# Splitting the expert weights at their use on ScalarE and VectorE, instead of ahead into a split copy in DRAM

## The chip, the cores and the metric

The kernel runs on one core of a Trainium2 chip. The metric is device microseconds of one execution, the median of several runs. Of the core's engines TensorE (PE) multiplies, ScalarE (ACT) computes functions and copies, VectorE (DVE) and GpSimd (POOL) do elementwise work, and SyncE (SP) only issues DMAs; ACT's and POOL's queues issue DMAs too.

## What is computed

One layer of an audio tower on x of shape (8, 750, 256): a context projection, attention with 16 heads, and a mixture of four experts of which each token takes two. The expert weights, w1 (4, 256, 1024) and w2 (4, 1024, 256), are what the change is about.

```python
h = _L0_tok_ref(x, L0_tok_W, L0_tok_b)                      # 8 batches of 744 tokens, 256 wide
h = h + _L0_attn_ref(_layernorm(h, axis=-1), Wk, Wq, Wv, Wp, bp)
h = h + _L0_ffn_ref(_layernorm(h, axis=-1), w1, b1, w2, b2, wr, br)
...
def _L0_ffn_ref(x, w1, b1, w2, b2, wr, br):
    logits = xf @ wr + br
    topk_vals, topk_idx = jax.lax.top_k(logits, K)
    gates = jax.nn.softmax(topk_vals, axis=-1)
    h = jax.nn.gelu(jnp.einsum('nd,edh->enh', xf, w1) + b1[:, None, :], approximate=False)
    y = jnp.einsum('enh,ehd->end', h, w2) + b2[:, None, :]
    c = jnp.einsum('eh,ehd->ed', jax.nn.gelu(b1, approximate=False), w2) + b2
    c_sum = c.sum(axis=0)
...
    out = jnp.einsum('nk,nkd->nd', gates, y_sel - c_sel + c_sum[None, None, :])
```

## The kernel before

Products that must be exact to float32 are made of two parts. A float32 operand is split into a top part, rounded to TensorE's format (`fp32r`), and the rest, and three matmuls per chunk (top by top, top by rest, rest by top) are added up. Whoever makes a split copies the operand to the top part first and then subtracts that from the operand.

The kernel writes an order of events by hand and runs the same order through one function per engine; an engine emits code for the events that concern it. `body_events` gives a batch of attention 104 slots (4 groups of heads with 26 score steps each). In each slot stands one event `st`: TensorE's scores (line 1447) into one of two banks `stb`, and ScalarE's exponential of them into `prob` (line 867). Beside it stand about one event `mx` for the row maxima of a later group: TensorE's scores (line 1428) into one of two banks `mxb`, VectorE's maximum (line 1065 or 1068). Beside the slots `put` places everything else: `x`, `tok`, `norm`, `turn`, `qk` for the next batch, `v`, `pv`, `fold` (DMAs by SP, lines 580 and 583), `recip` (VectorE, line 1094, which waits for the folds), `proj`, `gate`, `count`, `place`, `scatter` for the batch before. After each group the maxima are turned, negated (`mx_neg`, VectorE) and stored by SP into the stack `qst` (line 599), where the next group's first score step needs them. The last batch has no next batch beside it: no `x`, `tok`, `qk`, and its maxima end at about slot 65. VectorE's `early_table` stands at its slot 58.

The expert weights are handled in that order too. `w_all` holds w1 and w2 of four experts, eight blocks of 128 x 2048. In each batch four pieces of 128 x 512 are taken: `wload` (ScalarE's queue loads `wraw`, line 912), `wsplit` (GpSimd copies to `whi`, line 729, and subtracts to `wlo`, line 731), `wstore` (ScalarE's queue waits for `wlo` and stores both parts in `ws` in DRAM, line 916). In the first seven batches their slots are 2, 10, 13 and so on; in the last they end at slot 41. In the last batch SP then loads w2 of all experts, both parts, into `w2p` (`w2_load`, line 611, eight times 2 x 512 KB), ScalarE loads small constants (`small_load`, slot 50), and SP loads w1 of the first tile, both parts, 2 MB, into `w1s[0]` (`early_load`, line 618).

`ending` gives the order of the experts' stage: 34 tiles of 384 rows, each of one expert whose number is read from a table, with eight steps each. In a step TensorE makes `l1` of this step (6 matmuls, line 1524), ScalarE its GELU into `hf` (line 974), VectorE the split of it into `hp` (lines 1301 and 1303); TensorE makes `l2` two steps behind (9 matmuls, line 1540). At steps 3 and 5 the rows of the next tile are turned (`flip`), at step 1 VectorE adds the output `yo` (line 1315), and GpSimd gathers, adds and scatters `acc` (lines 780 to 789). SP's `feed` (line 643) loads the next but one tile's w1, both parts, at step 7 when all of the tile before it is done, and `fetch` (line 654) its rows behind it; the fetch of tile 4 waits until the output of tile 0 is stored. Beside tile 0 and tile 1 stands the last batch's end: `proj`, `norm2`, `gate`, `count` (TensorE's line 1416 waits for `rowsum`), `place`, `table`, `scatter`.

## Time and profile before

| | |
|---|---|
| median of 3 runs | 1689.45 us (1686.09 to 1692.04) |
| the profiled execution | 1681.01 us, span 1679.3 us |
| mean granted TensorE clock | 0.948 |
| busy, share of the span | PE 90%, DVE 63%, ACT 44%, POOL 50% |
| idle before the exponentials (line 867) | 368.9 us of ACT, 351.0 of it for TensorE |
| HBM read and written | 173.92 MB and 75.29 MB |

The span runs from the first to the last instruction, the execution's time has 1.7 us more around it. Busy shares are averages over stages with different limits: until about 96 us the weights and the first batch are prepared, until 1013 us run the eight batches of attention, and until the end the experts. A row of the timeline is a start, a duration, an engine (with a q for its queue alone), a line, an operation, what it writes and reads, a count, and in brackets how long the engine was idle ahead of it and what ended that.

### The profile page before, as it was taken

Reading aid. Unit: us, or ns where it says so; the run is one execution under the profiler, and the core shown is the slowest. Engines: PE = TensorE matmul, PEld = TensorE weight load, DVE = VectorE, ACT = ScalarE, POOL = GpSimd, SP = SyncE. Lnnn points to the kernel's source line nnn. Section 1 sums busy time; section 2 is a strip of 40 time slices with the busy share of each in tenths; the row PEclk is TensorE's granted clock in tenths of the full one; section 3 lists DMA queues with packets and bytes.
Section 4 is the critical chain, followed back from the end, with each engine's and each line's share of the span. In section 5 each row is a group of like instructions: output and inputs, shape, how many; then the busy total and the mean of one; then the engine's idle time right before and its main releaser. Section 6 shows DMA issues by size and latency. Waiting matters only on the chain.

```text
span 1679.3 us, 33288 instructions
## 1 busy us (share of the span) xinstructions
PE 1505.8 (90%) x10648; PEld 1177.2 (70%) x10648; DVE 1060.4 (63%) x3397; ACT 747.0 (44%) x1560; POOL 831.7 (50%) x928
## 2 busy tenths in 40 slices
PE   6698998997998988989988878899999999999997
PEld 5475575564664754755745426889999999999997
DVE  2466777686677687677776732755565555555553
ACT  1126645554565455456455541433333333333332
POOL 5315436646446457457364351355645444444444
PEclk9679999998998999999999878999999999999999
DMA  3613636636536456457266872555564554564560
GB/s 112 159 50 111 146 105 167 158 102 167 135 112 166 126 145 161 125 150 165 80 171 163 243 214 93 172 167 188 190 211 169 175 199 168 171 211 155 168 207 30
DMA packets 167548, 256.24 MB, mean 153 GB/s; under 512 B 31060, under 2 KB 98574, under 8 KB 167376
## 3 DMA queue, kind: packets, MB, share of 16 engines
q1 hardware_dynamic: 108816, 166.66, 34.4%
q10 hardware_dynamic: 34944, 50.34, 10.0%
q0 software_dynamic: 23616, 37.12, 7.8%
q8 instruction: 87, 1.43, 0.4%
q14 instruction: 85, 0.70, 0.1%
HBM read 173.92 MB, written 75.29 MB: 148 GB/s over the span
## 4 chain that ended last, share of the span: by engine, by line
PE 61%; issue 12%; DVE 12%; DMA 5%; ACT 4%; SPq 3%; POOL 3%; ACTq 0%; DVEq 0%; POOLq 0%
PE yb L1540 14%; PE l1b L1524 14%; PE pab L1360 9%; PE pvb L1472 7%; PE mxb L1428 6%; PE stb L1447 5%; DVE unused L1065 4%; DMA qst<-negp 2%; PE pab L1408 1%; SPq L599 1%; PE rb L1489 1%; ACT parts L941 1%; ACT hf L974 1%; POOL xs L708 1%; ACT prob L867 1%
## 5 line engine op out<-in xcount | busy, mean ns | idle before, releaser
L867 ACT ACTIVATE prob<-stb 124x496 f32<-124x496 f32 (+2 forms) x832 | 398.9, 505 | 368.9 <-PE stb L1447 351.0
L1065 DVE CUSTOM_DVE_ANT_0 unused<-mxb,mask_row 124x372 bf16<-124x372 f32 (+4 forms) x768 | 350.9, 484 | 79.4 <-PE mxb L1428 76.5
L1428 PE MATMUL mxb<-kst,qst 96*124 96x372 bf16 (+4 forms) x1024 | 312.2, 337 | 80.2 <-DVE mxp L1065 56.7
L1540 PE MATMUL yb<-w2p,hp 128*128 x2448 | 333.7, 281 | 12.1 <-DVE yo L1315 12.1
L1524 PE MATMUL l1b<-x2T,w1s 128*128 128x384 f32 x1632 | 338.8, 343 | 1.2 <-DVE x2T L1269 1.2
L1447 PE MATMUL stb<-qst,kst 99*124 99x372 bf16 (+4 forms) x1024 | 306.9, 333 | 32.8 <-ACT prob L867 18.5
L1540 PEld LDWEIGHTS yb<-w2p,hp 128*128 128x128 f32 x2448 | 319.3, 189 | 22.7 <-issue 22.6
L974 ACT ACTIVATE hf<-l1b,b1c 128x384 f32<-128x384 f32 x272 | 158.1, 581 | 344.6 <-PE l1b L1524 337.8
L1524 PEld LDWEIGHTS l1b<-x2T,w1s 128*128 128x128 f32 x1632 | 276.6, 190 | 1.5 <-DVE x2T L1269 1.4
L1428 PEld LDWEIGHTS mxb<-kst,qst 96*124 96x124 bf16 x1024 | 136.8, 142 | 168.0 <-DVE mxp L1065 105.2
L1301 DVE CAST hp<-hf 128x384 fp32r<-128x384 f32 x272 | 106.2, 391 | 230.5 <-ACT hf L974 225.1
L719 POOL TENSOR_SCALAR_AFFINE_SELECT prob<-prob 124x496 f32<-124x496 f32 x192 | 118.0, 623 | 268.9 <-ACT prob L867 267.8
L1447 PEld LDWEIGHTS stb<-qst,kst 99*124 99x124 bf16 x1024 | 133.4, 140 | 163.3 <-ACT prob L867 86.8
L708 POOL DMA_INDIRECT xs<-xrow,place x96 | 132.4, 1380 | 120.2 <-issue 120.2
L1472 PE MATMUL pvb<-prob,vaug 124*17 124x372 f32 (+2 forms) x2304 | 188.8, 444 | 2.9 <-POOL prob L719 2.9
L1303 DVE TENSOR_TENSOR hp<-hf,hp 128x384 fp32r<-128x384 f32 x272 | 164.0, 603 | 9.4
L780 POOL DMA_INDIRECT acc<-out,xg x102 | 105.8, 1037 | 110.2 <-DMA out<-acc,xg 89.1
L1068 DVE TENSOR_REDUCE mxp<-mxb 124x1 f32<-124x372 f32 (+1 forms) x256 | 129.9, 508 | 45.9 <-PE mxb L1428 42.7
L786 POOL TENSOR_TENSOR acc<-acc,yo 128x256 f32<-128x256 f32 x102 | 84.4, 847 | 146.6 <-DVE yo L1315 118.5
L789 POOL DMA_INDIRECT out<-acc,xg x102 | 104.4, 1024 | 26.3 <-issue 20.7
L1360 PE MATMUL pab<-tokw,xp 128*124 128x260 f32 x864 | 117.2, 291 | 0.0
L1360 PEld LDWEIGHTS pab<-tokw,xp 128*124 128x124 f32 x864 | 109.2, 187 | 1.1
(182 smaller groups left out, 1492.7 us busy)
## 6 DMA issues: line engine op xcount, KB each, us to landing
w1s<-ws SPq DMA_DIRECT2D x34, 2048.0 KB, 8.8
qk_s<-parts SPq DMA_DIRECT2D x64, 279.0 KB, 3.6
xg<-xs SPq DMA_DIRECT2D x34, 396.0 KB, 8.2
kst<-qk_s SPq DMA_DIRECT2D x32, 279.0 KB, 3.8
qst<-qk_s SPq DMA_DIRECT2D x32, 279.0 KB, 5.3
wraw<-in_w_all ACTq DMA_DIRECT2D x32, 256.0 KB, 4.1
ws<-whi ACTq DMA_DIRECT2D x32, 256.0 KB
ws<-wlo ACTq DMA_DIRECT2D x32, 256.0 KB
```

What stands on the lines that cost most here:

```text
L708: pool.indirect_dma_start(out=xs, out_offset=bass.IndirectOffsetOnAxis(ap=place[:, k, i:i + 1].bitcast(u32), axis=0), in_=xrow[:, i, :], i ...
L867: act.activation(dst, src, ACT.Exp, scale=DH ** -0.5).then_inc(exp_done, 1)
L974: act.activation(hf[:, n % HFB, :], l1b[n % L1B][:, 0:TILE], ACT.Gelu, bias=b1c[:, bass.ds(owners[t] * NM + m, 1)]).then_inc(gelu_done, 1)
L1065: done = dve.tensor_tensor_reduce(out=unused[:, n % 2, e * w:(e + 1) * w], in0=src, in1=mask_row[:, T - w:T], scale=1.0, scalar=-3.0e38, o ...
L1068: done = dve.tensor_reduce(top, src, AX.X, ALU.max)
L1303: dve.tensor_tensor(hp[1][:, n % HPB, :], hf[:, n % HFB, :], hp[0][:, n % HPB, :].bitcast(fp32), ALU.subtract).then_inc(h_split, 1)
L1360: done = nc.tensor.matmul(out, lhs[x][c], rhs[w][c], start=(n == 0), stop=(n == len(steps) - 1))
L1428: done = nc.tensor.matmul(out, qst[g % NG][0:ROWS, h + e, TT * i:TT * i + TT], kst[g % NG][0:ROWS, h + e, k0:k0 + w], start=True, stop=True)
L1447: done = nc.tensor.matmul(out, kst[g][:, h, TT * j:TT * j + TT], qst[g][:, h, q0:q0 + w], start=True, stop=True)
L1472: done = nc.tensor.matmul(pvb[2 * DH * h:2 * DH * h + DH + 1, s, q0 - s * HALF:q1 - s * HALF], vaug[:, j, HG * (g % NG) + h, :], p, start= ...
L1524: done = nc.tensor.matmul(l1b[n % L1B][:, 0:TILE], w1s[t % 2][:, w, c, 128 * m:128 * m + 128], x2T[x][:, t % 2, c, :], start=(k == 0), sto ...
L1540: done = nc.tensor.matmul(yb[i][:, 0:D], hp[x][:, n % HPB, 128 * i:128 * i + 128], w2p[w][:, bass.ds(owners[t], 1), m, :], start=(m == 0 a ...
```

## The change

The pieces, their split by GpSimd and the copy `ws` in DRAM are gone. Weights are loaded as they are, into `w1raw` (two buffers of 128 x 2 x 1024), and split in SBUF. For w2, ScalarE copies a block of 128 x 4 x 256 to the top part and VectorE subtracts, nine slots behind the load, in the last batch; its raw blocks share the memory of `w1raw[0]`, so a load from the third on waits for the split two before it. For w1, a tile's weights are split in four parts of 256 columns: parts 0 to 2 at steps 4, 6 and 7 of the tile before, part 3 at step 2 of the tile itself. `feed` moves from step 7 to step 2 and waits for splits, not for matmuls. `small_load` moves from slot 50 to 79, and the memory of some buffers is ordered anew.

```diff
-    for n, (load, split, store) in enumerate(((2, 10, 13), (19, 26, 29), (47, 57, 62), (67, 76, 98))):
-        if last:
-            load, split, store = ((2, 8, 11), (14, 19, 21), (24, 29, 31), (34, 39, 41))[n]
-        put(load, "wload", n)
-        put(split, "wsplit", n)
-        put(store, "wstore", n)
...
         for m, s in enumerate(W2_SLOT):
             put(s, "w2_load", m)
+            put(s + 9, "w2_split", m)
         put(30, "early_consts", 0)
         put(58, "early_table", 0)
-        put(50, "small_load", 0)
+        put(79, "small_load", 0)
         put(74, "early_load", 0)
         put(86, "early_load", 1)
+        for q in range(W1PARTS - 1):
+            put(92 + 3 * q, "w1_split", (0, q))
...
+W1PARTS = 4
+W1COLS = H // W1PARTS
...
-W2_SLOT = (20, 25, 30, 35, 46, 51, 56, 61)
+W2_SLOT = (22, 27, 32, 37, 43, 49, 55, 61)
...
+            if t + 1 < NTL and s in (4, 6, 7):
+                yield "expert", "w1_split", (t + 1, (4, 6, 7).index(s))
+            if s == 2:
+                yield "expert", "w1_split", (t, 3)
                 if t + 2 < NTL:
                     yield "expert", "feed", t + 2
+            if s == NM - 1:
                 if FIRST <= t + 3 < NTL:
                     yield "expert", "fetch", t + 3
...
+        w1raw = [keep("w1raw0", [128, KC, H])]
+        w2raw = [w1raw[0][:, p, :].rearrange("p (e d) -> p e d", e=NE) for p in range(2)]
...
-                        sp.wait_ge(wsplit_stored, ((NB - 1) * 4 + n // 2 + 1) * 32)
-                        for w in range(2):
-                            sp.dma_start(w2p[w][:, :, n, :].bitcast(fp32),
-                                         ws[NE:2 * NE, :, w, D * n:D * n + D].rearrange("e p d -> p e d")).then_inc(w2_loaded[n], 16)
+                        if n >= 2:
+                            sp.wait_ge(w2_split, n - 1)
+                        sp.dma_start(w2raw[n % 2][:, :, :],
+                                     wall[NE:2 * NE, :, D * n:D * n + D].rearrange("e p d -> p e d")).then_inc(w2_loaded[n], 16)
...
                     if t == 1:
                         sp.wait_ge(pv_full, NB * (NG * NT))
                     else:
-                        sp.wait_ge(l1_full, (t - 1) * NM)
+                        sp.wait_ge(w1_split, (t - 1) * W1PARTS)
                     e = owner_of(sp, t)
-                    sp.dma_start(w1s[t % 2][:, :, :, :].bitcast(fp32).rearrange("p w c d -> p (w c d)"),
-                                 ws[bass.ds(e, 1)].rearrange("o p w d -> (o p) (w d)"), max_dma_last_dim=W1RUN).then_inc(w1_loaded[t % 2], 16)
+                    sp.dma_start(w1raw[t % 2][:, :, :].rearrange("p c d -> p (c d)"),
+                                 wall[bass.ds(e, 1)].rearrange("o p d -> (o p) d"), max_dma_last_dim=W1RUN).then_inc(w1_loaded[t % 2], 16)
...
-                        pool.tensor_copy(whi[:, :], wraw[:, :]).then_inc(whi_ready, 1)
-                        pool.wait_ge(whi_ready, b * 4 + n + 1)
-                        pool.tensor_tensor(wlo[:, :], wraw[:, :], whi[:, :].bitcast(fp32), ALU.subtract).then_inc(wlo_ready, 1)
...
+            def w1_top_part(t, q):
+                if q == 0:
+                    if t == 1:
+                        act.wait_ge(proj_full, NB * NT)
+                    if t >= 2:
+                        act.wait_ge(l1_full, (t - 1) * NM)
+                    act.wait_ge(w1_loaded[t % 2], 16 * (t // 2 + 1))
+                cut = slice(W1COLS * q, W1COLS * q + W1COLS)
+                act.activation(w1s[t % 2][:, 0, :, cut], w1raw[t % 2][:, :, cut], ACT.Copy).then_inc(w1_top, 1)
...
-                        act.dma_start(wraw[:, :], wall[b, :, 512 * n:512 * n + 512]).then_inc(wraw_loaded, 16)
-                    if kind == "wstore":
-                        act.wait_ge(wlo_ready, b * 4 + n + 1)
-                        for w, half in enumerate((whi, wlo)):
-                            act.dma_start(ws[b, :, w, 512 * n:512 * n + 512], half[:, :].bitcast(fp32)).then_inc(wsplit_stored, 16)
+                    if kind == "w2_split":
+                        act.wait_ge(w2_loaded[n], 16)
+                        act.activation(w2p[0][:, :, n, :], w2raw[n % 2][:, :, :], ACT.Copy).then_inc(w2_top, 1)
...
+            def w1_split_part(t, q):
+                dve.wait_ge(w1_top, t * W1PARTS + q + 1)
+                cut = slice(W1COLS * q, W1COLS * q + W1COLS)
+                dve.tensor_tensor(w1s[t % 2][:, 1, :, cut], w1raw[t % 2][:, :, cut], w1s[t % 2][:, 0, :, cut].bitcast(fp32),
+                                  ALU.subtract).then_inc(w1_split, 1)
...
+                    if kind == "w2_split":
+                        dve.wait_ge(w2_top, n + 1)
+                        dve.tensor_tensor(w2p[1][:, :, n, :], w2raw[n % 2][:, :, :], w2p[0][:, :, n, :].bitcast(fp32),
+                                          ALU.subtract).then_inc(w2_split, 1)
...
-                        pe.wait_ge(w1_loaded[t % 2], 16 * (t // 2 + 1))
+                    if m % (NM // W1PARTS) == 0:
+                        pe.wait_ge(w1_split, t * W1PARTS + m // (NM // W1PARTS) + 1)
```

On ScalarE in the last batch, around slots 39 to 43, there stood before (`prob` is an exponential, `xrow` the normalized rows, `out<-res` a store):

```order
L867 ACTIVATE prob1<-stb0 124x310
L886 ACTIVATE xrow<-res,shift2,rstd2 124x256
L867 ACTIVATE prob1<-stb1 124x310
L916 DMA ws<-whi 128x512
L916 DMA ws<-wlo 128x512
L867 ACTIVATE prob2<-stb0 124x496
L886 ACTIVATE xrow<-res,shift2,rstd2 124x256
L907 DMA out<-res 112x6x256
```

and now:

```order
L871 ACTIVATE prob1<-stb0 124x310
L890 ACTIVATE xrow<-res,shift2,rstd2 124x256
L871 ACTIVATE prob1<-stb1 124x310
L914 ACTIVATE w2p0<-w1raw0 128x4x256
L871 ACTIVATE prob2<-stb0 124x496
L890 ACTIVATE xrow<-res,shift2,rstd2 124x256
L911 DMA out<-res 112x6x256
```

Two issues ahead of the exponential of `prob2` have become a copy of 1024 elements per partition.

On VectorE in the last batch, around slot 36, there stood before (`mxp` is a maximum, `mv2` and `veps2` belong to the norm of the batch before):

```order
L1065 ISA unused,mxp<-mxb0,mask_row 124x372
L1065 ISA mxp 124x1
L1105 BN_AGGR mv2<-stats2 124x2 x6
L1107 TENSOR_SCALAR shift2<-mv2 124x6
L1108 TENSOR_SCALAR veps2<-mv2 124x6
L1065 ISA unused,mxp<-mxb1,mask_row 124x372
L1065 ISA mxp 124x1
```

and now:

```order
L1079 ISA unused,mxp<-mxb0,mask_row 124x372
L1079 ISA mxp 124x1
L1119 BN_AGGR mv2<-stats2 124x2 x6
L1121 TENSOR_SCALAR shift2<-mv2 124x6
L1122 TENSOR_SCALAR veps2<-mv2 124x6
L1050 TENSOR_TENSOR w2p1<-w1raw0,w2p0 128x4x256
L1079 ISA unused,mxp<-mxb1,mask_row 124x372
L1079 ISA mxp 124x1
```

A subtraction of 1024 elements has come in ahead of the next maximum.

On ScalarE in a tile of the experts, steps 3 to 6, there stood before (`hf` is a GELU, `x2T0` the turned rows' top part; an ISA row sets the GELU's bias):

```order
L974 ACTIVATE hf<-l1b0,b1c 128x384
L989 ACTIVATE x2T0<-rb 128x384
L974 ISA
L974 ACTIVATE hf<-l1b1,b1c 128x384
L974 ISA
L974 ACTIVATE hf<-l1b2,b1c 128x384
L989 ACTIVATE x2T0<-rb 128x384
L974 ISA
L974 ACTIVATE hf<-l1b0,b1c 128x384
```

and now:

```order
L976 ACTIVATE hf<-l1b1,b1c 128x384
L991 ACTIVATE x2T0<-rb 128x384
L976 ISA
L976 ACTIVATE hf<-l1b2,b1c 128x384
L848 ACTIVATE w1s0<-w1raw0 128x2x256
L976 ISA
L976 ACTIVATE hf<-l1b0,b1c 128x384
L991 ACTIVATE x2T0<-rb 128x384
L976 ISA
L976 ACTIVATE hf<-l1b1,b1c 128x384
L848 ACTIVATE w1s0<-w1raw0 128x2x256
```

Copies of 512 elements stand behind the GELUs of steps 4 and 6.

## Rows read from the trace of the kernel before

**Rows 1.** Busy by stretch: us; PE, PEld, DVE, ACT, POOL busy; clock; DMA share; GB/s
```profile
439.70:556.10 116.40, 104.95 (x779) 68.00 (x777) 86.10 (x323) 63.44 (x140) 64.32 (x74) 0.96 0.55 141
...
936.90:967.50 30.60, 24.72 (x151) 11.59 (x149) 21.85 (x102) 16.99 (x36) 7.42 (x11) 0.83 0.89 286
...
980.80:1012.50 31.70, 26.54 (x155) 9.19 (x157) 1.93 (x5) 16.54 (x36) 17.41 (x19) 0.68 0.63 177
1290.00:1490.00 200.00, 196.56 (x1397) 193.05 (x1396) 113.18 (x244) 75.68 (x144) 95.03 (x99) 1.00 0.55 183
```

**Rows 2.** TensorE's waits, 96 to 903 us: total, times, longest
```profile
PE mxb L1428 <- DVE mxp L1065: 44.6, 78, 1.7
...
PE stb L1447 <- DMA qst<-negp: 10.3, 9, 4.4
...
PE pvb L1472 <- POOL prob L719: 0.8, 1, 0.8
```

**Rows 3.** Groups of instructions by line: busy us, mean ns, idle before
```profile
L731 POOL TENSOR_TENSOR wlo<-wraw,whi 128x512 fp32r<-128x512 f32 x32 | 40.7, 1272 | 2.7
...
L729 POOL CAST whi<-wraw 128x512 fp32r<-128x512 f32 x32 | 19.6, 613 | 3.3 <-DMA wraw<-in_w_all 3.2
```

**Rows 4.** The pieces' DMA issues, by tile: shortest, median and longest ns
```profile
L912 ACTq DMA_DIRECT2D wraw<-in_w_all x32: 338/346/383, 97.0 to 939.7; - x32
...
L916 ACTq DMA_DIRECT2D ws<-whi x32: 338/344/402, 110.9 to 947.5; - x32
L916 ACTq DMA_DIRECT2D ws<-wlo x32: 448/452/517, 111.3 to 947.9; - x32
```

**Rows 5.** Timeline, batch 4, slot 67
```profile
523.62 0.35 ACTq L912 DMA_DIRECT2D wraw<-in_w_all  x1
...
523.97 0.42 PE L1447 MATMUL stb<-qst,kst 99*124 99x496 bf16 x1 [0.24 <-ACT prob L867]
```

**Rows 6.** Timeline, last batch, slots 10 to 13
```profile
916.23 0.92 DVE L1094 RECIPROCAL invs<-sums 48x124 f32<-48x124 f32 x1 [3.74 <-issue]
...
917.61 0.67 PE L1428 MATMUL mxb<-kst,qst 96*124 96x248 bf16 x2 [2.70 <-DVE mxp L1065]
```

**Rows 7.** Timeline, last batch, slots 42 and 43
```profile
949.06 0.67 PE L1447 MATMUL stb<-qst,kst 99*124 99x496 bf16 x1 [1.90 <-ACT prob L867]
...
950.87 0.67 PE L1447 MATMUL stb<-qst,kst 99*124 99x496 bf16 x1 [0.63 <-ACT prob L867]
```

**Rows 8.** Timeline, last batch, slots 58 to 61: the early table's first step, and TensorE
```profile
968.58 0.15 DVE L1192 TENSOR_TENSOR cnt<-base,ecap 1x4 f32<-1x4 f32 x1
...
972.58 0.57 PE L1428 MATMUL mxb<-kst,qst 96*124 96x372 bf16 x1 [3.36 <-DVE mxp L1065]
```

**Rows 9.** Groups by line: copies on ScalarE and a subtraction on VectorE
```profile
L923 ACT ACTIVATE spare<-pvb 128x744 f32<-128x744 f32 x32 | 25.2, 789 | 1.4 <-PE pvb L1472 1.4
...
L842 ACT ACTIVATE qkvw<-prob 128x1536 fp32r<-128x1536 f32 x1 | 1.5, 1467 | 0.0
...
L1292 DVE TENSOR_TENSOR dall<-b2row,crow 128x1024 f32<-128x1024 f32 x1 | 1.2, 1219 | 0.0
```

**Rows 10.** Timeline, VectorE, a steady tile, steps 2 to 5
```profile
1455.86 0.98 DVE L1303 TENSOR_TENSOR hp<-hf,hp 128x384 fp32r<-128x384 f32 x1
...
1458.13 0.36 DVE L1301 CAST hp<-hf 128x384 fp32r<-128x384 f32 x1 [1.29 <-ACT hf L974]
...
1458.52 0.56 DVE L1303 TENSOR_TENSOR hp<-hf,hp 128x384 fp32r<-128x384 f32 x1
...
1462.67 0.36 DVE L1301 CAST hp<-hf 128x384 fp32r<-128x384 f32 x1 [0.67 <-ACT hf L974]
```

**Rows 11.** TensorE's waits, 1010 to 1110 us (first row), 1110 to 1640 us (others)
```profile
PE pab L1416 <- DVE rowsum L1150: 2.2, 1, 2.2
...
PE yb L1540 <- DVE yo L1315: 9.8, 29, 0.7
PE rb L1489 <- DMA xg<-xs: 2.8, 1, 2.8
```

44 lines of the change are left out of this document (20 added, 24 removed).

## Prediction

> **What bounds the kernel now.** I read the busy time by stretch first, then who TensorE waits for, then the timeline where a wait is long. [rows 1] gives four stretches. In batch 4 of 8 TensorE is busy 104.95 of 116.40 us and VectorE 86.10. In the experts' steady stretch TensorE is busy 196.56 of 200 us at full granted clock, ScalarE 75.68 and VectorE 113.18: TensorE alone is the bound there, and the others have room. In the last batch, from 936.9 to 967.5 us, TensorE is busy 24.72 of 30.60 us, VectorE 21.85, the granted clock is 0.83, and after 980.8 us it is 0.68. So three stages have three limits, and the change touches each differently.
>
> In the first seven attention batches (96 to 903 us) TensorE's long waits are for VectorE's row maxima, 44.6 us, and for the DMA of the negated maxima, 10.3 us; for GpSimd it waits once, 0.8 us [rows 2]. I count a batch's time in "slots", one score step `st` (one exponential) each, 104 per batch.
>
> **Term A, what is removed from the first seven batches.** A piece costs GpSimd 0.613 + 1.272 = 1.885 us [rows 3], so 28 pieces are 52.8 us. TensorE waits 0.8 us for GpSimd in that whole stretch, so this is worth nothing; VectorE hides it. ScalarE's queue issues three DMAs per piece, 0.346 + 0.344 + 0.452 = 1.14 us [rows 4], 32 us for 28 pieces. ScalarE is busy 63.44 of 116.40 us [rows 1], and I find one place per batch where TensorE then waits: slot 67, the issue at 523.62 us, wait 0.24 us [rows 5]; 7 x 0.24 = 1.7 us. At slot 62 two issues stand ahead of the exact split of a q/k piece for which VectorE waits; an estimate of 0.2 us, 7 x 0.2 = 1.4. The load of slot 2 shares the engines with the folds that VectorE waits for at slot 10; that wait is 3.74 us in the last batch [rows 6] and much the same before; the load moves 256 KB, a tenth of a us of gain each, 0.7. One of the nine waits for the negated maxima is 4.4 us long, the other eight are 0.74 on average [rows 2]; the long one comes right after a piece's load of slot 67. Half of the 3.6 us excess is 1.8. Sum: -5.6 us. Bounds: 0 (all of it hidden, as the 52.8 us of GpSimd are) and -12 (the whole excess, 3.6, and a quarter of the 32 us of issues passed on to TensorE, 8).
>
> **Term B, the last batch.** Removed: TensorE's waits of 1.90 and 0.63 us at slots 42 and 43 [rows 7], where ScalarE stands behind GpSimd's split and then issues the stores: -2.5. Removed too: two stores of 256 KB that share the DMA engines with the folds of slot 10, behind which TensorE waits 2.70 us [rows 6]; I take -0.5. Together -3.0.
>
> Added: eight w2 pieces, ScalarE's copy of 1024 elements and VectorE's subtraction. The copy lies between 789 ns for 744 elements and 1467 ns for 1536 [rows 9], so 1.03 us; the subtraction is 1.22 us, the row with 1024 elements [rows 9]. VectorE's subtraction waits for the copy, and ScalarE begins it after the exponential of the same slot, when VectorE is about done with its maximum: 0.4 to 0.7 us of waiting. Behind the waiting VectorE stand the next maxima, and TensorE has two buffers for them. Six pieces (slots 31, 36, 41, 46, 52, 58) fall while maxima are still made. Lower bound: VectorE's 21.85 us [rows 1] plus 6 x (1.22 + 0.4) = 31.6 us, against a stretch of 30.6 - 2.5 = 28.1: +3.5. Upper bound: each hold passes on whole, 6 x (1.22 + 0.7) = +11.5. The nearest precedent is the early table at slot 58: VectorE begins its small steps at 968.58 us and TensorE gets its maximum at 972.58, 4.0 us later, of which the maximum itself is 0.7; TensorE waits 3.36 us [rows 8], so the whole hold, and that is the upper end; against it, VectorE is idle a quarter of this stretch. I take +7. The pieces of slots 64 and 70 hold ScalarE alone (maxima end at slot 65): 1.03 less what it idles, 2 x 0.4 = +0.8. The three w1 parts at slots 92, 95 and 98 are copies of 512 elements, an estimate of 0.6 us from the same two rows, where ScalarE is busy 16.54 of 31.70 us [rows 1]: 3 x 0.33 = +1.0. VectorE is idle there. The 1.1 us of `small_load` issues move from slot 50 to 79, ScalarE loaded in both: 0. TensorE's granted clock is 0.83 where the new holds come; a tenth less over its 24.7 busy us is 3 us; I take half, +1.5, bounds 0 and 6. The loads themselves are half the bytes of before, and land ahead of the copies nine slots on. Sum of B: -3.0 + 7 + 0.8 + 1.0 + 1.5 = +7.3; bounds +2.3 and +17.
>
> **Term C, tile 0 of the experts.** VectorE works without a pause through its first five steps, and TensorE waits 2.2 us for `rowsum` [rows 11]. Ahead of it now come part 3 of tile 0 (step 2, half behind GpSimd's `rstd2`) and part 0 of tile 1 (step 4). A subtraction of 512 elements is 0.69 us, an estimate between 0.56 for 384 [rows 10] and 1.22 for 1024: 0.5 + 0.7 = +1.2; bounds 0 and +3.
>
> **Term D, the queue of SP.** `feed` now comes at step 2, and each stands behind the previous `fetch`. For tile 4 that fetch waits for the output of tile 0, and TensorE then waits 2.8 us for its rows [rows 11]. The weights of tile 4 are issued right behind it and are needed on ScalarE one step later, not at the next tile: ScalarE's GELUs stand behind that wait. +0.8; bounds -2 (less traffic, earlier landings) and +3.
>
> **Term E, the other tiles.** Each gets 4 x 0.6 us on ScalarE and 4 x 0.69 on VectorE in a tile of 18.0 us (126 matmuls, of 1397 in 200 us [rows 1]). Behind VectorE's last work of step 2 are 1.29 us of idle time, behind step 4's 0.67 [rows 10], and TensorE waits in this stretch for `yo` only, 9.8 us over 29 tiles, never for a split GELU [rows 11]. The subtraction of step 4 is thus 0.02 us longer than its gap. Weights are ready a tile ahead except part 3, which is ready at step 2 for step 6. So 0. If the cover were gone, every 0.1 us would cost 3.3.
>
> **Sum.** -5.6 + 7.3 + 1.2 + 0.8 = +3.7 us. The profiled execution took 1681.01 us, 8.4 below the median of the three runs, 1689.45; on its own scale the changed kernel takes 1684.7, on the median's 1693.2. I give 1693.
>
> **A rule weighed.** VectorE's subtraction of step 2 takes 0.98 us beside GpSimd's addition and 0.56 at step 3 without it [rows 10]. By the Trainium skill, SBUF — State Buffer, "Who interferes with whom", a VectorE instruction with two SBUF inputs and a GpSimd instruction that reads SBUF exclude each other for a whole instruction. The rows agree with it. It is a rival below, since the change puts 144 such subtractions on VectorE; without it the sum is +3.7, with it at the eight long ones +7.1.
>
> **The rivals.**
> *The holds pass on whole (slower).* The mechanism is term B's upper end: VectorE stands for the copy, TensorE for VectorE, and the clock falls in the gaps. A -5.6; B -3.0 + 11.5 + 0.8 + 1.0 + 4 for the clock; C and D +2.8: +11.5, 1701. It decides from about 1 us passed on per piece. For it: [rows 8]. Against it: VectorE's idle quarter.
> *The copy's traffic was worth more, and the holds hide (faster).* 25 MB of pieces and half of the experts' weight traffic go; A at -9, B at its lower end of +2.3, C and D 0: -6.7, and so 1683. For it: the unprofiled runs are 5 to 11 us above the profiled one, so something varies with the load. Against it: TensorE's few waits for a DMA.
> *Every tile pays (slower).* If the GELU's split comes late by 0.5 us in 33 tiles, +16.5 on top of the forecast: 1710. Against it: [rows 11].
> *GpSimd and VectorE exclude each other at the new places (slower).* 0.42 us [rows 10] on each of the eight w2 pieces, +3.4: 1697. GpSimd is busy only part of that stretch.
>
> **Chances.** About 0.3%, 5 us, is what a measurement of this kernel can tell from no change: 1684.4 to 1694.5 is "same". Forecast 0.37; holds pass on whole 0.27; more given back 0.23; every tile pays 0.07; exclusion 0.06. So faster 0.23, same 0.37, slower 0.40. The likeliest single case is the forecast, at the upper edge of "same", though more of the chance is on the slower side. The range, 1681 to 1706, leaves out the rival of the tiles and the outer ends of the two next to it.
>
> **What would show it.** Right: batches 1 to 6 shorter by 0.5 to 1 us each; in the last batch waits of 1 to 1.5 us for VectorE behind the w2 pieces, and no wait for `wlo`; the steady tile still 18.0 us. Wrong: a tile that is longer by a tenth of a us or more; ScalarE standing for a load of weights; batches shorter by 2 us or more each; w2 pieces that TensorE doesn't notice; or a slower clock in the last batch than 0.8 from slot 31 on, which would cost more than all else.

## The result, and the profile after

| | kernel before | changed kernel |
|---|---|---|
| median of 20 runs each, us | 1685.95 (1680.60 to 1692.82) | 1692.18 (1685.51 to 1701.78) |
| profiled execution: time / span, us | 1681.01 / 1679.3 | 1689.44 / 1687.7 |
| mean granted clock | 0.948 | 0.944 |

The ratio is 1.0033, with a 95% interval of 1.0018 to 1.0049: slower by a third of a per cent. The interval leaves out 1, while the median lies inside the 1684.4 to 1694.5 us that the prediction called "same". The forecast of 1693 us lies 0.8 from the median. Part of that is luck in the base: the three runs it started from had a median of 1689.45, the twenty have 1685.95. The forecast step was +3.7 us, the step by the ratio is 0.0033 x 1686 = +5.6 (3.0 to 8.3 by its interval), and between the two profiled executions it is +8.4.

Busy time by stretch, after (columns as in [rows 1]): the same four stretches: of batch 4, of the last batch from slot 31 to 58, of its end, and of the steady tiles.

```profile
437.90:553.20 115.30, 103.83 (x780) 67.53 (x779) 85.98 (x325) 63.26 (x140) 57.28 (x66) 0.97 0.48 116
...
933.00:966.40 33.40, 26.37 (x151) 12.85 (x149) 27.59 (x105) 21.48 (x42) 6.49 (x8) 0.80 0.46 134
981.00:1013.30 32.30, 25.61 (x152) 8.61 (x154) 5.59 (x9) 17.77 (x37) 16.66 (x18) 0.63 0.55 156
1290.00:1490.00 200.00, 196.21 (x1390) 192.60 (x1389) 147.27 (x287) 98.12 (x188) 102.58 (x99) 1.00 0.39 123
```

VectorE is busy 27.59 us from slot 31 to 58, where it was 21.85. In the steady tiles VectorE goes from 113 to 147 us of 200 and TensorE stays at 196: that stretch hides the splits, as forecast.

TensorE's waits, after: in batches 1 to 7 (first two rows), and in the tiles 0 to 4 (last two).

```profile
PE mxb L1444 <- DVE mxp L1079: 42.3, 78, 1.4
PE stb L1463 <- DMA qst<-negp: 11.4, 10, 4.4
```

```profile
PE pab L1432 <- DVE rowsum L1164: 3.0, 1, 3.0
...
PE rb L1505 <- DMA xg<-xs: 5.0, 1, 5.0
```

The first pair answers to [rows 2] and has hardly moved. The second answers to [rows 11]: the waits of 2.2 and 2.8 us have become 3.0 and 5.0. The new work, by line (shortest, median and longest ns), has medians close to the estimates of 1.03, 1.22, 0.6 and 0.69 us:

```profile
L914 ACT ACTIVATE w2p<-w1raw x8: 1047/1052/1068, 935.5 to 980.6; 128x1024 fp32r<-128x1024 f32 x8
...
L1050 DVE TENSOR_TENSOR w2p<-w1raw,w2p x8: 1198/1226/1226, 936.6 to 981.7; 128x1024 fp32r<-128x1024 f32 x8
...
L848 ACT ACTIVATE w1s<-w1raw x136: 614/622/632, 1003.6 to 1662.0; 128x512 fp32r<-128x512 f32 x136
...
L1026 DVE TENSOR_TENSOR w1s<-w1raw,w1s x136: 665/685/1250, 1004.2 to 1663.5; 128x512 fp32r<-128x512 f32 x136
```

So the typical prices of the instructions were right, and what they do to their neighbours is the question. The next table cuts each profiled execution at the same events (exponentials of the score steps, first GELU of a tile), us; only "to tile 0" ends at tile 0's first matmul, 2.3 to 2.6 us ahead of its first GELU. The first four kernels hold the old copy pieces (the second not in its last batch), the others don't; the experiments below say what each is.

| kernel | batches 1-7 | last: slots 0-31 | 31-64 | 64-103 | to tile 0 | tile 0 | tiles 0-3 | tiles 4-32 |
|---|---|---|---|---|---|---|---|---|
| before | 806.8 | 34.2 | 37.8 | 37.8 | 24.5 | 25.4 | 85.1 | 525.0 |
| pieces_back | 809.3 | 34.0 | 43.4 | 39.6 | 23.8 | 28.0 | 92.4 | 526.0 |
| w2_ahead | 810.0 | 34.5 | 37.9 | 40.2 | 23.9 | 27.8 | 92.4 | 526.4 |
| five_xg_before | 808.3 | 34.5 | 37.9 | 38.1 | 24.5 | 25.3 | 80.6 | 525.4 |
| after | 803.1 | 33.4 | 41.8 | 38.5 | 23.5 | 28.3 | 91.8 | 526.2 |
| tile0_clear | 805.8 | 33.9 | 41.2 | 38.3 | 23.3 | 27.1 | 87.0 | 526.7 |
| five_xg | 805.0 | 33.7 | 42.1 | 38.9 | 23.9 | 28.4 | 83.6 | 527.0 |
| plain_low | 807.4 | 33.6 | 41.5 | 38.3 | 23.5 | 28.4 | 89.1 | 526.6 |
| w2_late | 807.0 | 33.4 | 32.1 | 39.7 | 29.2 | 28.3 | 91.1 | 526.0 |
| w2_gpsimd | 804.9 | 33.5 | 41.0 | 42.0 | 23.7 | 27.9 | 90.2 | 526.5 |
| w2_six | 804.9 | 33.9 | 32.1 | 40.0 | 23.3 | 28.5 | 92.2 | 526.7 |
| combined | 807.8 | 33.9 | 32.1 | 40.5 | 24.3 | 25.7 | 84.2 | 528.1 |
| feed_first | 807.1 | 33.7 | 42.4 | 39.1 | 23.7 | 28.0 | 87.0 | 525.6 |
| six_and_five | 803.3 | 33.9 | 32.1 | 40.8 | 24.2 | 27.3 | 83.6 | 526.9 |

From before to after that is -3.7, -0.8, +4.0, +0.7, -1.0, then +6.7 to the start of tile 4 and +1.2 from there; with 0.6 at the start and 0.7 at the end it makes 8.4 (rounded).

### The profile page after: what moved, and what is told of

It is laid out like the page before. It is cut to its first block, busy times and chain, and to the rows that moved or that the text cites. A ratio compares the mean times of both kernels' runs of the same rounds, so it can differ in the third digit from the quotient of the medians.

```text
span 1687.7 us, 33509 instructions
## 1 busy us (share of the span) xinstructions
PE 1508.5 (89%) x10648; PEld 1178.9 (70%) x10648; DVE 1166.7 (69%) x3541; ACT 824.4 (49%) x1704; POOL 797.4 (47%) x864
## 3 DMA queue, kind: packets, MB, share of 16 engines
q1 hardware_dynamic: 87184, 126.81, 28.3%
## 4 chain that ended last, share of the span: by engine, by line
PE 61%; issue 12%; DVE 11%; DMA 5%; ACT 5%; POOL 3%; SPq 3%; ACTq 0%; DVEq 0%; POOLq 0%
PE yb L1557 14%; PE l1b L1541 14%; PE pab L1376 9%; PE pvb L1488 8%; PE mxb L1444 6%; PE stb L1463 5%; DVE unused L1079 4%; DMA qst<-negp 2%; PE pab L1424 1%; PE rb L1505 1%; POOL xs L710 1%; ACT parts L941 1%; SPq L601 1%; ACT hf L976 1%; DVE mxp L1082 1%
## 5 line engine op out<-in xcount | busy, mean ns | idle before, releaser
L1463 PE MATMUL stb<-qst,kst 99*124 99x372 bf16 (+4 forms) x1024 | 307.5, 334 | 34.1 <-ACT prob L871 18.4
L774 POOL DMA_INDIRECT acc<-out,xg x102 | 117.7, 1154 | 138.0 <-DMA out<-acc,xg 116.9
L783 POOL DMA_INDIRECT out<-acc,xg x102 | 111.3, 1091 | 26.3 <-issue 20.7
L1026 DVE TENSOR_TENSOR w1s<-w1raw,w1s 128x512 fp32r<-128x512 f32 x136 | 105.7, 777 | 24.3 <-ACT w1s L848 24.2
```

What stands on the lines that cost most here:

```text
L1463: done = nc.tensor.matmul(out, kst[g][:, h, TT * j:TT * j + TT], qst[g][:, h, q0:q0 + w], start=True, stop=True)
```

## The experiments

**The pieces back (`pieces_back`).** The 28 pieces of batches 1 to 7 as dead work.

```diff
+    if not last:
+        for n, (load, split, store) in enumerate(((2, 10, 13), (19, 26, 29), (47, 57, 62), (67, 76, 98))):
+            put(load, "wload", n); put(split, "wsplit", n); put(store, "wstore", n)
```

> The changed kernel with the old copy pieces put back in batches 1 to 7 as dead work (28 pieces: load, GpSimd's split, two stores; nobody reads the DRAM copy). Theory: what term A removed is worth about 3 us, the shift of the last batch's first exponential from 902.6 to 899.6 us, so this kernel starts its last batch at 902 to 903 us and takes about 3 us more than the changed kernel (ratio to before about 1.005). Rival: the 3 us were a clock drop more or less in a batch (a drop is worth about 1.2 us), the pieces are hidden, and the ratio stays that of the changed kernel, 1.003.

Ratio to before 1.007 (1.005 to 1.009), from six runs; against the changed kernel 1.0070/1.0033, so +6 us, give or take some 4. Batches 1 to 7 took 809.3 us. One pair of traces can't settle three us, since a batch is a us longer or shorter with the clock; all 14 can better. With the pieces the four kernels take 806.8 to 810.0, mean 808.6; without them the ten take 803.1 to 807.8, mean 805.6. The removal is worth about 3.0 us in the traces. The rival (nothing) falls. The ratio asks for more than that: this kernel's last batch, which has no old piece in it, also took 117.0 us where the changed kernel's took 113.7, and why is not known.

**w2 ahead again (`w2_ahead`).** All 32 pieces back, w2 loaded as two parts, no w2 split in the last batch.

```diff
-            put(s + 9, "w2_split", m)
...
+                        sp.wait_ge(wsplit_stored, ((NB - 1) * 4 + n // 2 + 1) * 32)
+                        for w in range(2):
+                            sp.dma_start(w2p[w][:, :, n, :].bitcast(fp32), ws[NE:2 * NE, :, w, D * n:D * n + D]...)
```

> The changed kernel with the w2 matrices split ahead again (all 32 pieces and the copy in DRAM as before, w2 loaded as two parts), so that no w2 piece stands on ScalarE and VectorE in the last batch; the w1 splits stay where the change put them. Theory: the w2 pieces cost the last batch 3.9 us (109.8 to 113.7), and term A gave 3 us, so the two nearly cancel here; the last batch is 109 to 110 us long again, and what is left over before is tile 0 (+3.0) and tile 3 (+3.8): ratio to before about 1.004. Rival: the w2 pieces are the whole of the loss, and the ratio is 1.000.

Ratio 1.0032 (1.0009 to 1.0056): as expected, the changed kernel's. The stretch of slots 31 to 64 is 37.9 us again, to a tenth that of before, while tile 0 and tiles 0 to 3 stay long (27.8, 92.4). So the losses there belong to the w1 side of the change (the splits and the earlier `feed`), not to the w2 pieces. The last batch was 112.6 us, not 109 to 110: its end, with the three w1 copies, took 40.2.

**Room in tile 0 (`tile0_clear`).**

```diff
-        for q in range(W1PARTS - 1):
+        for q in range(W1PARTS):
             put(92 + 3 * q, "w1_split", (0, q))
...
+            if t == 0 and s in (6, 7):
+                yield "expert", "w1_split", (1, s - 6)
+            if t == 1 and s in (0, 2):
+                yield "expert", "w1_split", (1, 2 + s // 2)
```

> The changed kernel with the w1 splits of tile 0's time moved: part 3 of tile 0 goes to slot 101 of the last batch, and the parts of tile 1 to steps 6 and 7 of tile 0 and steps 0 and 2 of tile 1. Theory: the two splits ahead of VectorE's row sum made TensorE wait 3.0 us where it waited 2.2, and the granted clock fell to 0.58 behind that; so the wait is 2.2 us or less, the clock stays at 1.00 from 1064 to 1070 us, tile 0 takes 25.4 us, where it took 28.3, and the kernel is 2.5 to 3 us faster than the changed kernel (ratio to before about 1.0015). Rival: tile 0's length hangs on something else (the longer chain through ScalarE), and it stays at 28. In tile 3 both keep the wait of about 5 us for the rows of tile 4.

Ratio 1.0015 (1.0000 to 1.0030), the number expected, on another path; by the intervals it is not told apart from the changed kernel's 1.0033. The wait for `rowsum` was 2.2 us, but the clock still fell (to 0.72 from 1064 to 1070 us), tile 0 took 27.1 us, and tile 1 grew from 19.0 to 21.1, as the parts moved into its steps 0 and 2 stood ahead of the output there:

```profile
PE pab L1437 <- DVE rowsum L1169: 2.2, 1, 2.2
PE yb L1562 <- DVE yo L1336: 1.8, 1, 1.8
```

The gain came in tile 3, where the wait for the rows was 1.8 us and not 5.0. The fetch of tile 4's rows stands 72.6 us behind the start of tile 0, where it stood 75.5. So the length of tiles 0 to 3 isn't a sum of TensorE's waits: it hangs on when these rows arrive, and what TensorE doesn't lose before, it loses at tile 3.

**A fifth buffer (`five_xg`, `five_xg_before`).** The fetch of tile 4 no longer waits for tile 0's output. `xg4` lies behind `w1s1`.

```diff
-L1B, HFB, HPB, XGB = 3, 4, 4, 4
+L1B, HFB, HPB, XGB = 3, 4, 4, 5
+            return xg4[:, :, :] if t % XGB == XGB - 1 else xg[:, t % XGB, :, :]
```

> The changed kernel with a fifth buffer for the gathered rows, so that the fetch of tile 4 no longer waits for the output of tile 0. Theory: the fetch is issued when the last scatter is done, by about 1103 us, where it was issued at 1114.7; the wait of 5.0 us in tile 3 is gone with the clock drop behind it, tile 3 takes 18.1 us where it took 26.4, and the kernel is 8 us faster than the changed kernel (ratio to before about 0.9985). Rival: the rows come late by the scatters themselves, the wait only shrinks by 1 or 2 us, and the ratio is 1.002.

> The kernel before with a fifth buffer for the gathered rows, the same edit that took the changed kernel from 1.0033 to 0.9988. Theory: the kernel before loses 4.5 us in tile 3 (22.6 us against 18.1), so it becomes 4 to 5 us faster (ratio 0.997 to 0.998), and of the changed kernel's extra 8 us in tile 3 only the 3.8 us above that are the change's own. Rival: the wait moves to the next fetch, and the ratio is 1.000.

The ratios are 0.9988 (0.9974 to 1.0001) and 0.9975 (0.9952 to 0.9998). SyncE's queue, the kernel before first, then the changed kernel, then `five_xg`:

```profile
1109.17 0.40 SPq L654 DMA_DIRECT2D xg<-xs  x1
```

```profile
1114.73 0.40 SPq L656 DMA_DIRECT2D xg<-xs  x1
1115.90 0.38 SPq L645 DMA_DIRECT2D w1raw<-in_w_all  x1
```

```profile
1104.59 0.40 SPq L660 DMA_DIRECT2D xg<-xs  x1
```

Tile 3 takes 18.1 and 18.3 us, without a wait for rows. It is shown that the chain that arrives late is GpSimd's: twelve scatters, then gather, add and store of tile 0's output, then the fetch. In the kernel before it was already late by 4.5 us; with the buffer, the changed kernel is still 3.0 us behind there (83.6 against 80.6), which is tile 0. That is read from the traces; the two ratios are not told apart.

**Is it the subtraction that slows GpSimd (`plain_low`)?** For 17 parts (part 3 of tile 0, tiles 1 to 4) ScalarE writes both halves as plain copies; the lower half is wrong there.

```diff
+                if (t, q) in PLAIN:
+                    act.activation(w1s[t % 2][:, 1, :, cut], w1raw[t % 2][:, :, cut], ACT.Copy).then_inc(w1_split, 1)
```

> The changed kernel, but the lower parts of w1 for part 3 of tile 0 and for tiles 1 to 4 are written by ScalarE as a second plain copy (so these tiles are computed with a wrong lower part; the amount of TensorE work is the same), and VectorE has no subtraction there. It asks what made the rows of tile 4 late. Theory: GpSimd's scatters and gathers stand still while VectorE runs a subtraction with both inputs in SBUF (single scatters took 1.67 and 2.41 us in the changed kernel, 1.35 in the kernel before). Then the 12 scatters take about 17.3 us together again, where they took 19.4, the time from the first scatter to the fetch of tile 4 falls from 43.0 to about 40.5 us, TensorE's wait for the rows from 5.0 to about 3, and the kernel is 3 to 4 us faster than the changed kernel (ratio to before about 1.001). Rival: the order in SP's queue makes the wait, which stays at 5 us, and the ratio is 1.003 less the 0.7 us of tile 0's split.

Ratio 1.0025 (1.0008 to 1.0041); the wait for rows was 3.2 us, the scatters 18.4 us, first scatter to fetch 41.2. The wait went as the theory said, the scatters half way, the time not to be told from the changed kernel's. The wait for `rowsum` stayed at 3.0 us: ScalarE's second copy there, 0.62 us ahead of a GELU, took the place of the subtraction. And `tile0_clear` and `five_xg` keep the subtractions and have scatters of 17.5 us. So the w1 subtractions as such are not the answer. Scatter by scatter, the traces show a pattern. In the 14 profiles together, 81 of the 168 scatters begin while VectorE is in a subtraction with both inputs in SBUF (of `hp` or `w1s`) that still has 0.1 us or more to go; 74 of the 81 take 1.46 to 2.01 us. Of the other 87, 76 take 1.34 to 1.49 us. There are 2 such scatters in the kernel before, 7 in the changed kernel and 6 in `plain_low`, where all six met a subtraction of `hp`, which every kernel has. This is a pattern and not a test, and it has exceptions on both sides (7 and 11). One stall of GpSimd between the sixth and the seventh ranges from 5.5 to 8.5 us over the kernels, more than the effect in question, and stays open.

**The order in SyncE's queue (`feed_first`).**

```diff
+                if t + 2 == FIRST:
+                    yield "expert", "fetch", FIRST
...
-                if FIRST <= t + 3 < NTL:
+                if FIRST < t + 3 < NTL:
```

> The changed kernel with one swap in the queue of SP: the weights of tile 4 are asked for ahead of the rows of tile 4, not behind them. It tests term D as the prediction told it (weights that stand behind the fetch). Theory of the prediction: ScalarE, which stood 2.5 us for a load of weights, no longer stands, and tile 4 begins 0.8 to 1 us earlier after the fetch (15.3 us where it was 16.4); ratio to before about 1.0028. Rival, for which the other runs speak: tile 3 is set by when the fetch can be issued, 75.5 us after tile 0's start in the changed kernel and 69.8 before, which the swap leaves alone, so the ratio stays at 1.0033 and the wait for the rows at 5 us.

In the changed kernel ScalarE stood once for a load of weights, and not here:

```profile
ACT w1s L848 <- DMA w1raw<-in_w_all: 2.5, 1, 2.5
```

The trace shows tile 3 at 22.0 us, where it was 26.4: fetch to tile 4 takes 13.9 us instead of 16.4 (the 2.5 us of that row), and the fetch came 2.0 us sooner after the first scatter. The ratio does not show it: 1.0034 (1.0010 to 1.0058), eight runs. Its interval is too wide for 2.5 us, so only one trace speaks for the prediction's mechanism, at three times its price.

**The w2 pieces on GpSimd (`w2_gpsimd`).** Only the engine of the subtraction is changed.

```diff
-                        dve.wait_ge(w2_top, n + 1)
-                        dve.tensor_tensor(w2p[1][:, :, n, :], w2raw[n % 2][:, :, :], ...
+                        pool.wait_ge(w2_top, n + 1)
+                        pool.tensor_tensor(w2p[1][:, :, n, :], w2raw[n % 2][:, :, :], ...
```

> The changed kernel with the subtraction of the eight w2 pieces on GpSimd instead of VectorE (about 2.5 us each, twice the 1.27 us of the old pieces' 512 elements), ScalarE's copies where they were. It tells VectorE's share of the last batch's loss from ScalarE's. Theory: the hold is that of VectorE's maxima, so slots 31 to 64 take 37 to 39 us where they took 41.8, and the kernel is 2 to 4 us faster than the changed kernel (ratio to before about 1.0015). Rival: ScalarE's copies, the late first load and the clock are what costs, and the stretch stays above 41 us; or the masks of GpSimd come late by 2 us and TensorE waits for them.

Ratio 1.0055 (1.0034 to 1.0076), no gain, though not clear of the changed kernel's interval either. The first slots gained (31 to 46: 16.0 us, 19.2 in the changed kernel), the later ones lost more (46 to 64: 25.0 and 22.6; 64 to 103: 42.0 and 38.5). Behind slot 64 the rival of the expectation is what the waits show: TensorE stood for GpSimd's masks of `prob`, 5.2 us there, where it was 2.1 in the changed kernel.

```profile
PE pvb L1488 <- POOL prob L721: 5.2, 3, 2.9
```

Ahead of slot 64 the timeline shows another loss:

```profile
960.28 2.35 POOL L728 TENSOR_TENSOR w2p<-w1raw,w2p 128x1024 fp32r<-128x1024 f32 x1 [1.93 <-ACT w2p L918]
...
968.60 2.35 POOL L728 TENSOR_TENSOR w2p<-w1raw,w2p 128x1024 fp32r<-128x1024 f32 x1
```

```profile
960.42 2.28 DVE L1165 TENSOR_TENSOR_SCAN upto<-restart,chosen 124x24 f32<-124x24 f32 x1
...
967.56 3.47 DVE L1210 TENSOR_TENSOR over<-cut,steps 1x64 f32<-1x64 f32 x1
```

The scan takes 195 to 198 ns in all eight batches of the changed kernel. Here it begins 0.14 us after GpSimd's subtraction and ends 0.07 after it. The comparison of 64 elements, begun while GpSimd was at a scatter, ends 0.08 us after the subtraction behind that. VectorE stood for GpSimd's instructions to their ends. That is what the Trainium skill says in SBUF — State Buffer, "Who interferes with whom": a VectorE instruction with two inputs in SBUF and a GpSimd instruction that reads SBUF exclude each other, and the one that issues first keeps the way. The trace agrees for the scan; the comparison began 1.04 us ahead of the subtraction and still ended behind it, so the order of issue did not decide there.

**The w2 pieces late (`w2_late`, `w2_six`).** VectorE alone copies and subtracts, at slots where no maxima are made; ScalarE has no w2 copy. First with the two raw buffers, then with six. Three things move with them: the raw loads from the third on (to slots 74 and later, with six buffers to 54 and later), the load of tile 0's weights (slot 98 or 90), and tile 0's first three w1 parts, which go behind the batch, between the two constant steps.

```diff
+W2_AT = (73, 76, 80, 83, 87, 90, 94, 97)      # w2_late
+W2_AT = (73, 75, 77, 79, 81, 83, 86, 88)      # w2_six
-            put(s + 9, "w2_split", m)
+            put(W2_AT[m], "w2_split", m)
...
+                        dve.tensor_copy(w2p[0][:, :, n, :], w2raw[n % 2][:, :, :]).then_inc(w2_top, 1)
...
+        with nc.sbuf_tensor("w2more", [128, 4, NE, D], fp32) as more:      # w2_six, in w1s0's place
+            w2raw += [more[:, p, :, :] for p in range(4)]
```

> The changed kernel with the eight w2 pieces split by VectorE alone (copy and subtraction) at slots 73 to 97 of the last batch, where no maxima are made, and tile 0's first three w1 parts between the two constant steps behind the batch. Theory: the pieces' cost sits in slots 31 to 64, where maxima stand behind them (41.8 us, against 37.8 before with 2.5 us of waits for the old pieces in it), so that stretch falls to 35 to 37 us, the last batch takes 107 to 109 us where it took 113.7, and the kernel is 4 to 6 us faster than the changed kernel (ratio to before about 1.000). Rival: VectorE's 17 us late in the batch, or the load of tile 0's weights that must now wait for the last piece, delay the constant steps or tile 0 by as much, and the ratio stays at 1.003.

> The kernel with the w2 pieces late on VectorE, now with six raw buffers (four in the place that tile 0's split weights take later) and the pieces at slots 73 to 88. With two buffers VectorE stood 19.7 us for raw loads, its last piece ended at 1016.8 us, and TensorE waited 6.5 us for it at the constant step. Theory: with the loads ahead, the last piece ends by 1006 us, the last batch stays at 105 to 106 us, the stretch from the last exponential to tile 0's first matmul falls from 29.2 to 24 to 25 us, and the kernel is 7 to 8 us faster than the changed kernel (ratio to before about 0.998 to 0.999). Rival: the gain of the last batch is given back again, by the load of tile 0's weights that waits for the last piece, and the ratio stays at 1.002.

The ratios are 1.0021 (1.0006 to 1.0036) and 0.9983 (0.9969 to 0.9997). Busy time from slot 31 to 64, one row each: before, after, `w2_late`.

```profile
936.90:974.70 37.80, 27.90 (x163) 13.22 (x161) 28.44 (x130) 19.61 (x43) 12.21 (x15) 0.83 0.91 288
```

```profile
933.00:974.80 41.80, 29.73 (x163) 14.57 (x161) 35.31 (x136) 24.88 (x49) 11.26 (x12) 0.78 0.46 132
```

```profile
936.90:969.00 32.10, 23.89 (x163) 12.04 (x161) 28.53 (x130) 19.15 (x42) 10.07 (x12) 0.95 0.27 71
```

These are the most useful rows of the study. The same 163 matmul records take TensorE 23.89 us at a clock of 0.95, 27.90 at 0.83 and 29.73 at 0.78. Without pieces of either kind the stretch takes 32.1 us, and VectorE is busy 28.5 of them, more than any other engine. The new pieces cost 9.7 us: in TensorE's account 5.8 more of busy time, at the slower clock, and 3.9 more of gaps. The old pieces cost 5.7: 4.0 of busy time and 1.7 of gaps. VectorE's account of the same stretch is another: with the new pieces it is busy 6.8 us longer and idle 2.9 longer, with the old ones as busy and 5.8 longer idle. Both accounts add up, and no run holds the clock while the pieces go, so how much the clock by itself costs is not shown. For the new pieces the loads are not the cause: with six buffers the stretch has a DMA share of 0.46, as in the changed kernel, and takes 32.1 us too. The kernel before has a share of 0.91 there, and no run separates its w2 loads from its pieces. In `w2_late` most of the gain was lost again behind the batch, as its second expectation had it: VectorE stood for raw loads, the last piece ended at 1016.8 us, the split `gb1p` stood behind it on VectorE, and TensorE began its constant step at 1017.20, 0.1 us after that (the profile names no releaser for the wait).

```profile
DVE w2p L1050 <- DMA w1raw<-in_w_all: 19.7, 4, 8.5
```

```profile
1016.90 0.19 DVE L1203 TENSOR_TENSOR gb1p<-gb,gb1p 128x32 fp32r<-128x32 f32 x1
```

```profile
PE rb L1523 <- issue: 6.5, 1, 6.5
```

With six buffers VectorE stands for no load, and the way to tile 0 is 23.3 us, not 29.2.

**Put together (`combined`, `six_and_five`).** `combined` is `w2_six` and `five_xg`, with tile 0's four parts ahead of tile 0 and tile 1's at steps 6, 7, 3 and 4; `six_and_five` is the first two alone.

```diff
+            if t == 0 and s in (6, 7):
+                yield "expert", "w1_split", (1, s - 6)
+            if t == 1 and s in (3, 4):
+                yield "expert", "w1_split", (1, s - 1)
```

> Three edits on the changed kernel together: the w2 pieces late on VectorE with six raw buffers, all four w1 parts of tile 0 ahead of tile 0 (the parts of tile 1 at steps 6 and 7 of tile 0 and 3 and 4 of tile 1), and the fifth buffer for gathered rows. Theory: the gains add, as each takes away another wait: 7 us in the last batch, 1 to 3 in tiles 0 and 1, 7.6 in tile 3 (the fifth buffer alone took the changed kernel from 1.0033 to 0.9988); the ratio to before is 0.992 to 0.995, and tile 0 to the start of tile 4 takes 81 to 82 us where it took 91.8. Rival: with the row fetch early the chain through VectorE's table steps binds, tiles 0 and 1 stay at 47 us, and the ratio is 0.996.

> The w2 pieces late on VectorE with six raw buffers, and the fifth buffer for gathered rows, with tile 0's and tile 1's w1 splits where the changed kernel has them. In the kernel with all three edits TensorE waited 3.1 us in tile 1 for a part of w1 that stood too late among VectorE's steps (tile 1 took 22.4 us). Theory: the two gains are in different stretches and add: 5.0 thousandths (1.0033 to 0.9983) and 4.5 (1.0033 to 0.9988), so the ratio to before is 0.994, with tile 1 at 19.0 us, tile 3 at 18.1 and tile 0 to the start of tile 4 at 83.6 us. Rival: the gains don't add, since the chain of GpSimd binds at the next fetch, and the ratio stays at 0.997.

The ratios are 0.9972 (0.9958 to 0.9985) and 0.9956 (0.9938 to 0.9974). In `combined` tile 0 was right at last (25.7 us, its clock at 1.00), but tile 1 took 22.4, as a part of w1 stood too late:

```profile
PE l1b L1559 <- DVE w1s L1042: 3.1, 1, 3.1
```

Without that move the ratio is the lowest of the study, below both `w2_six` (0.9983) and `five_xg` (0.9988). From the changed kernel's 1.0033 the two edits alone would add to 0.9938, the lower end of its interval. It is not told apart from `combined`, nor from `five_xg_before` (0.9975), which has the fifth buffer and keeps the old pieces.

## Why the prediction came out as it did

**The total held, all five of its terms were off, by 1.2 to 4.4 us, and in part they cancelled.** By the traces of before and after:

| term | forecast, us | measured, us |
|---|---|---|
| A, batches 1 to 7 | -5.6 (0 to -12) | -3.7 in the pair, -3.0 over 14 traces |
| B, last batch | +7.3 (+2.3 to +17) | +3.9, and -1.0 on the way to tile 0 |
| C, tile 0 | +1.2 (0 to +3) | +2.9 |
| D, SyncE's queue, tile 3 | +0.8 (-2 to +3) | +3.8 |
| E, steady tiles | 0 | +1.2 |

The forecast's terms add to +3.7, the measured ones to +7.1, and 1.3 us at the two ends of the span were in no term: by this pair of profiles the step is +8.4, more than twice the forecast. By the ratio of all runs it is +5.6. That 1693 lies by the median is the luck of the base and of errors of both signs; D came out beyond its own bounds.

**Term A: right side, wrong place; the step that failed is that GpSimd's 52.8 us of splits are "worth nothing".** I gave it slot 67, slot 62, the folds and the long wait for the negated maxima. That long wait is still there, 4.36 us at slot 77 of the same batch, and slot 67 too:

```profile
416.91 0.57 PE L1463 MATMUL stb<-qst,kst 99*124 99x372 bf16 x1 [4.36 <-DMA qst<-negp]
...
521.52 0.42 PE L1463 MATMUL stb<-qst,kst 99*124 99x496 bf16 x1 [0.24 <-ACT prob L871]
```

The second is the wait of [rows 5], to the hundredth, with no piece near it. What shrank is TensorE's wait for VectorE in slots 51 to 54, over batches 1 to 7: 16.4 to 16.9 us in the four kernels with old pieces, 13.6 to 14.4 in the ten without, 2.6 us of the 3.0. The timeline of batch 4 shows how the larger part of it came about, the kernel before first:

```profile
505.12 0.63 POOL L729 CAST whi<-wraw 128x512 fp32r<-128x512 f32 x1
505.32 0.55 DVE L1134 TENSOR_TENSOR above<-above,level 124x96 f32<-124x96 f32 x1
506.32 0.34 PE L1428 MATMUL mxb<-kst,qst 96*124 96x310 bf16 x1 [1.66 <-DVE mxp L1065]
```

```profile
503.15 0.26 DVE L1148 TENSOR_TENSOR above<-above,level 124x96 f32<-124x96 f32 x1
503.87 0.34 PE L1444 MATMUL mxb<-kst,qst 96*124 96x310 bf16 x1 [1.37 <-DVE mxp L1079]
```

A piece's copy runs on GpSimd, a small VectorE instruction with both inputs in SBUF that begins 0.20 us into it takes 0.55 us and not 0.26, and the maximum behind it, and TensorE, come 0.29 us later. That instruction takes 0.54 to 0.55 us in batches 2 to 7 of all four kernels with pieces, and 0.26 in all ten without: six times 0.29 is 1.7 us. So GpSimd did cost TensorE time, by way of VectorE, where TensorE's waits for GpSimd show 0.8 us. Two items of the sum (slots 62 and 2) had no row behind their size. The waits at slot 13, where the folds of slot 2's item end, are 3.8 us in all before and 3.2 after, but 3.4 in `pieces_back` and 4.3 in `five_xg`, so the pieces are not what moves them. That the batches would be shorter by 0.5 to 1 us each was about right (0.4 to 0.5); the reasons given were not.

**Term B: the step that failed is the removal, "-2.5".** What I priced as added in slots 31 to 58, 7 us and 1.5 for the clock, measured 8.7 (24.7 us in `w2_late`, 33.4 in the changed kernel). What I priced as removed there, the waits of [rows 7], measured 5.9 (30.6 against 24.7). Without the pieces the granted clock is 0.95 from slot 31 to 64. I read the 0.83 of [rows 1] as a given of the stretch, and charged the clock only to the new pieces. What of the 5.9 is clock and what are the doubled w2 loads of the kernel before is not separated. The forecast's sign held: TensorE noticed the pieces. At the first one ScalarE waited for the load, though I had written that loads land ahead of the copies:

```profile
935.48 1.06 ACT L914 ACTIVATE w2p<-w1raw 128x1024 fp32r<-128x1024 f32 x1 [1.33 <-DMA w1raw<-in_w_all]
936.44 1.32 ACT L871 ACTIVATE prob<-stb 124x372 f32<-124x372 f32 x3
936.57 1.23 DVE L1050 TENSOR_TENSOR w2p<-w1raw,w2p 128x1024 fp32r<-128x1024 f32 x1 [1.60 <-ACT w2p L914]
```

From slot 0 to 31 the stores' removal gave 0.8 (forecast 0.5); from 64 on it is +0.7, where 1.8 was forecast.

**Term C: the wait was about right, the clock was left out.** TensorE's wait for `rowsum` grew by 0.8 us (1.2 forecast). One of the two subtractions stands ahead of the row sum, not both as I had it:

```profile
1057.16 0.69 DVE L1026 TENSOR_TENSOR w1s<-w1raw,w1s 128x512 fp32r<-128x512 f32 x1
...
1062.79 0.17 DVE L1164 TENSOR_REDUCE rowsum<-chosen 124x4 bf16<-124x24 f32 x1
...
1062.99 0.67 DVE L1026 TENSOR_TENSOR w1s<-w1raw,w1s 128x512 fp32r<-128x512 f32 x1
```

Behind the wait TensorE's granted clock fell towards half (0.58 on average in six us), where it had kept 1.00 in the kernel before:

```profile
1058.00:1064.00 6.00, 3.01 (x20) 2.69 (x19) 5.55 (x23) 2.42 (x5) 0.00 (x0) 0.85 0.01 3
1064.00:1070.00 6.00, 6.00 (x28) 6.00 (x27) 2.76 (x10) 1.78 (x4) 0.00 (x0) 0.58 0.00 0
```

Six us at 0.58 are 2.5 us lost against 1.00. In all ten profiles with the wait of 3.0 us the clock fell behind it, and the tile takes 27.3 to 28.5 us. Of the four with 2.2 us it held in three (25.3 to 25.7 us) and fell in `tile0_clear`. So 0.8 us more of waiting cost 2 to 3.

**Term D: a wait with a chain behind it was priced as a queue.** I saw the 2.8 us wait for rows, and priced a reordering of 0.8 us. But TensorE waits there for GpSimd's chain, which starts in tile 0. From the start of tile 0 to the fetch it is 69.8 us before and 75.5 after: 3.0 of the 5.7 come from the scatters' later start, which is term C in the chain, and 2.7 from what follows up to the fetch, 2.2 of it in the twelve scatters (17.2 us before, 19.4 after). From the fetch to tile 4 it is 15.3 and 16.4, ScalarE's wait for the weights being in the latter. Together that is the +6.7 of tiles 0 to 3, whichever tile TensorE spends it in. The queue's order, all that I had priced, costs 2.5 us by the trace of `feed_first`.

**Term E** was off by 1.2 us in 29 tiles: TensorE's wait for `yo` was 0.3 us as before in most, and 0.8 or 0.9 in a few; the typical tile is 18.08 us in both.

**The rivals.** "The holds pass on whole" is the nearest in its mechanism, since in slots 31 to 58 the pieces passed on more than VectorE's time; its total of 1701 was too high by the removal (its C and D stand in the sum with 2.8, where the terms give 2.0). "The copy's traffic was worth more" falls as a total and in A, which gave 3 us and not 9; in the last batch more was given back than priced, and there the traffic's part is open. "Every tile pays" falls by the steady tile. The exclusion of VectorE and GpSimd is real, but not at the place where the rival put it (the w2 subtractions take 1.20 to 1.23 us in all eight pieces); the change took some of it away, at slot 51.

## What to carry to other kernels

The granted clock of a stretch is not a given of it: the same matmuls ran at 0.95, 0.83 and 0.78 as the side work changed. When an edit takes a gap away, or adds one, price TensorE's busy time at the other clock too; here that was more than half of each price in TensorE's account. Put side work not where the engine has idle time on average, but where nobody waits for it: the same eight splits cost 9.7 us beside the maxima, and at slots 73 to 88, all on VectorE, some 2 us, once their loads were ahead (slots 64 to 103 took 40.0 us, against 37.8 in the kernel before and 38.5 in the changed one). Don't price an engine's work at nothing because the bound engine hardly waits for it: GpSimd's copies held VectorE at slot 51, and TensorE waited for VectorE. And before pricing a wait for a DMA, follow its chain to where it starts, since a delay there comes back at the end of it.
